# A dense mixture-of-experts layer on one core, rewritten to compute only the chosen pairs of token and expert

## The chip, the core and the metric

The kernel runs on one core of a Trainium2 chip. The metric is the device time of one execution in microseconds (us). The core has a matrix engine (TensorE, PE in the views, with its weight loads in a row of their own, PEld), VectorE (DVE), ScalarE (ACT), GpSimd (POOL) and SyncE (SP), which computes nothing and issues most of the DMAs. The engines run side by side, each through its own list in order, and meet at semaphores.

## What is computed

Two layers over x of shape 2 x 512 x 128, in fp32: 1024 tokens of width H = 128. The first is a mixture of E = 8 experts, of which each token uses two; the second is a filter over time that acts on each channel alone, followed by a fixed rotation of groups of four channels. Cut to what matters:

```
xn     = rms_w * x * rsqrt(mean(x*x) + 1e-6)
gate   = xn @ wg_W + wg_b + (genre @ gg_W + gg_b)
w, i   = top_k(softmax(gate), 2)                     # two of eight experts per token
cw     = sum(one_hot(i, 8) * w)                      # weight of each expert, 0 where it isn't chosen
h1     = relu(x @ W1[e] + b1[e])                     # 128 -> 256
h2     = relu(h1 @ W2[e] + b2[e])                    # 256 -> 256
out_e  = h2 @ W3[e] + b3[e]                          # 256 -> 128
x1     = x + sum_e(out_e * cw[e])
y      = x1 + rotate(filter(x1))                     # linear in a token's channels: x1 @ mix
```

## The kernel before

It is dense: every expert is computed for every token. The work is cut into 16 units, one for each expert and each half (batch) of 512 tokens, with the tokens in the columns. A unit is two products of layer 1, four of layer 2 and two of layer 3, each 128 rows deep, 128 wide and 512 columns long. Each of these is made of three passes of type fp32r: both operands are split into a high part, rounded to fp32r, and a low part that is the rest, and the passes are high times high, high times low and low times high (`product`, L645 to L647). So PE runs 16 x 24 passes of 512 columns. The splitting is work for ACT and DVE: ACT writes the relu twice (L377 as fp32 and L380 as fp32r), DVE subtracts them (L479); the weights are split too (L365, L474). The weight of an expert is multiplied into layer 2's output on DVE (L492), so that layer 3 can add all experts up in two PSUM banks, `acc[0]` and `acc[1]`, one for each half. For the first two experts the weights are not there yet, so their results are kept apart (`plain`) and weighted later.

The order of the work is written by hand in each engine's block. Weights are loaded once per expert, 512 KB each, into four buffers by SP. The routing (top two of eight) is a chain of small instructions on DVE (L548 to L592), of 128 x 64 elements each, laid between large ones. POOL makes the rotation matrix `mix` by some 18 tiny instructions that wait for one another (L320 to L340), then the power -0.5 that gives 1/rms (`rinv`, L343). At the end `finish` multiplies x1 by `mix`, ACT and DVE copy the result out of PSUM, and five DMAs store it.

At the start PE runs nine products of zeros (`WARM_UP`, L722), so that it is at speed when the data come.

Of the kernel before, what the change touches and what calls it, by code (L numbers as in the profile page):

```python
# [28 lines left out]
F32 = mybir.dt.float32  # L29
F32R = mybir.dt.float32r  # L30
BF16 = mybir.dt.bfloat16
ACT = mybir.ActivationFunctionType
# [3 lines left out]
P = 128  # L36
# [7 lines left out]
UNITS = E * B  # L44
STACK = (0, 32, 64)
# [9 lines left out]
W_HALF = W_COLS // 2  # L55
WARM_UP = 9
PLAIN = 2
RAW, SPLIT = 4, 3
# [11 lines left out]
def moe_rotate(nc, x, x_t, small, gate_rows, weights, biases, b3, out):  # L70
    cw_dram = nc.dram_tensor("cw_dram", [E, T * P], F32, kind="Internal").ap()
    part_dram = [nc.dram_tensor(f"cw_part{i}_dram", [E, T * P], F32, kind="Internal").ap() for i in range(2)]

    ctx = ExitStack()
    with ctx:
# [10 lines left out]
        x_hi = sb("x_hi", [P, B, S], F32R)  # L86
        x_lo = sb("x_lo", [P, B, S], F32R)
        x_tok = sb("x_tok", [P, T, H])
        x_sq = sb("x_sq", [P, T, H])
        zero = sb("zero", [P, 1], BF16)  # L90
        sm = sb("sm", [P, SMALL_COLS])
        gr = sb("gr", [B * (G + 2), 1 + B * E])
        bias = sb("bias", [P, E, 2 * MC])

        b3_raw = sb("b3_raw", [P, H])
        b3_parts = sb("b3_parts", [P, H], F32R)
        cw_parts = sb("cw_parts", [P, T * P], F32R)

        w_raw = [sb(f"w_raw{i}", [P, W_COLS]) for i in range(RAW)]
        w_hi = [sb(f"w_hi{i}", [P, W_COLS], F32R) for i in range(SPLIT)]  # L100
        w_lo = [sb(f"w_lo{i}", [P, W_COLS], F32R) for i in range(SPLIT)]
        cw_all = [sb(f"cw_all{e}", [P, T * P]) for e in range(E)]

        h1 = [sb(f"h1_{b}", [P, MC, S]) for b in range(B)]
        h1_hi = [sb(f"h1_hi{b}", [P, MC, S], F32R) for b in range(B)]
        h1_lo = [sb(f"h1_lo{b}", [P, MC, S], F32R) for b in range(B)]
        z2 = [sb(f"z2_{b}", [P, MC, S]) for b in range(B)]
        h2_hi = [sb(f"h2_hi{b}", [P, MC, S], F32R) for b in range(B)]
        h2_lo = [sb(f"h2_lo{b}", [P, MC, S], F32R) for b in range(B)]
        plain = [sb(f"plain{u}", [P, S]) for u in range(B * PLAIN)]  # L110
        base = [sb(f"base{b}", [P, S]) for b in range(B)]
        x1T = sb("x1T", [P, B, S])
        out_sb = sb("out_sb", [P, B, S])

        minus_half = sb("minus_half", [P, T])
# [10 lines left out]
        first = sb("first", [P, T, E])  # L126
        rest = sb("rest", [P, T, E])
        chosen = sb("chosen", [P, T, E])
        total = sb("total", [P, T])
        scale = sb("scale", [P, T])  # L130
        cw = sb("cw", [P, E, T])
        cw_rows = sb("cw_rows", [E * T, P])
        cw_rows_hi = sb("cw_rows_hi", [E * T, P], F32R)
        cw_rows_lo = sb("cw_rows_lo", [E * T, P], F32R)
# [16 lines left out]
        ps1 = [pb(f"ps1_{c}") for c in range(MC)]  # L151
        ps2 = [[pb(f"ps2_{b}_{m}") for m in range(MC)] for b in range(B)]
        acc = [pb(f"acc{b}") for b in range(B)]

        gate_ps = acc[1][:, 0:T * E].rearrange("p (t e) -> p t e", e=E)
        gbias_ps = acc[1][:, T * E:T * E + B * E]
        cwT_ps = acc[0][0:E * T, 0:P]
        ps_unit1 = ps2[1]  # L160

        PIECES = [(0, 0, 2, ps1[0]), (0, 2, 2, ps1[1]), (1, 0, 2, ps2[0][0]), (1, 2, 1, ps2[0][1]), (1, 3, 1, ps2[1][0])]
# [9 lines left out]
        x_tok_in = [sem(f"x_tok_in{b}") for b in range(B)]  # L172
        w0_in = [sem(f"w0_in{i}") for i in range(3)]
        small_in = sem("small_in")
        gr_in = sem("gr_in")
        b3_in = sem("b3_in")
        raw_in = [sem(f"raw_in{i}") for i in range(RAW)]
        bias0_in = sem("bias0_in")
        bias_in = sem("bias_in")
        cw_in = [sem(f"cw_in{e}") for e in range(E)]  # L180
        cw_out = sem("cw_out")
        part_out = sem("part_out")
        part_in = sem("part_in")
# [3 lines left out]
        parts_zeroed = sem("parts_zeroed")  # L187
        b3_zeroed = sem("b3_zeroed")
        b3_parts_done = sem("b3_parts_done")
        x_sq_1_done = sem("x_sq_1_done")  # L190
        x_hi_0_done = sem("x_hi_0_done")
        x_hi_1_done = sem("x_hi_1_done")
        x_lo_done = sem("x_lo_done")
        wg_ready = sem("wg_ready")
        gate_done = sem("gate_done")
        rms_step = sem("rms_step")
        rinv_done = sem("rinv_done")
        route = sem("route")
        exp_done = sem("exp_done")
# [4 lines left out]
        part_split = sem("part_split")  # L204
        w_hi_done = sem("w_hi_done")
        w_lo_done = sem("w_lo_done")
        l1_done = sem("l1_done")
        h1_act = sem("h1_act")
        h1_lo_done = sem("h1_lo_done")
        l2_done = sem("l2_done")  # L210
        plain_act = sem("plain_act")
        z2_done = sem("z2_done")
        h2_hi_done = sem("h2_hi_done")
        h2_lo_done = sem("h2_lo_done")
        l3_done = sem("l3_done")
        plain_out = sem("plain_out")
        base_step = [sem(f"base_step{b}") for b in range(B)]
        mix_done = sem("mix_done")
        x1_done = sem("x1_done")
        fin_done = sem("fin_done")  # L220
        out_ready = sem("out_ready")
        last_ready = sem("last_ready")
        pool_order = sem("pool_order")

        tokens = x.rearrange("b (t p) h -> p (b t) h", p=P)
        PLAIN_U = B * PLAIN

        block = ctx.enter_context(nc.Block())


        def split_count(e, part):

# [605 lines left out]
```

## Time and profile before

| what | value |
|---|---|
| device time, median of 3 runs | 103.54 us (103.46 to 103.73) |
| the profiled execution's own time | 104.04 us |
| its span, first to last instruction | 102.2 us |
| PE busy | 98.0 us, 96% |
| DVE busy | 79.6 us, 78% |
| ACT busy | 75.9 us, 74% |
| POOL busy | 12.6 us, 12% |
| DMA moved | 10.37 MB |

The time is what the device counts for an execution; the span is what the profile's instructions cover, so 1.84 us of the profiled execution lie around the span. That execution was 0.50 us above the median. A busy PE is one with a record open; since the records of successive products overlap, the pitch from start to start tells what a product costs, not its length.

### The profile page before, as it was taken

To read this page: it belongs to the slowest core of one execution; us is meant where nothing else is said; L and a number is where in the kernel's file an instruction comes from. 1 tells how busy PE (TensorE), PEld (TensorE's weight loads), DVE (VectorE), ACT (ScalarE), POOL (GpSimd) and SP (SyncE) were. 2 spreads that over 40 slices of the span, in tenths; PEclk is the share of its full clock that TensorE was granted. 3 is DMA by queue.
4 is the path that set the end of the run, shared out by engine and by line. 5 is a ranking of instruction groups with operands and counts; after the bars stand their busy time and mean duration, and the time that the engine had idled before them with its cause. 6 is when DMAs were issued, how large, how long until landed. Compare 5 with 4: busy or idle time off the path is not lost.

```text
span 102.2 us, 1377 instructions
## 1 busy us (share of the span) xinstructions
PE 98.0 (96%) x430; PEld 77.6 (76%) x430; DVE 79.6 (78%) x134; ACT 75.9 (74%) x135; POOL 12.6 (12%) x30
## 2 busy tenths in 40 slices
PE   6999999999999999999999999999999999999980
PEld 2488888885888888888888888868887688878770
DVE  0448987998664969697997969696997969699940
ACT  3469999999999969685939576785939586784250
POOL 5188887000000000000000000000000000000000
PEclk9999999999999999999999999999999999999998
DMA  2999930000018999577000000000000000000016
GB/s 58 328 309 289 380 127 0 0 0 6 3 59 313 327 402 409 224 292 298 19 0 0 0 0 0 0 0 0 0 0 0 6 0 0 3 0 0 0 29 176
DMA packets 6654, 10.37 MB, mean 101 GB/s; under 512 B 1672, under 2 KB 4320, under 8 KB 6648
## 3 DMA queue, kind: packets, MB, share of 16 engines
q1 hardware_dynamic: 6216, 9.84, 27.8%
q10 hardware_dynamic: 432, 0.46, 1.3%
q8 instruction: 3, 0.05, 0.2%
q14 instruction: 3, 0.02, 0.1%
HBM read 9.67 MB, written 0.62 MB: 101 GB/s over the span
## 4 chain that ended last, share of the span: by engine, by line
DVE 32%; PE 32%; ACT 25%; issue 8%; DVEq 0%; POOL 0%; ACTq 0%; POOLq 0%
DVE z L492 10%; DVE h_lo L498 8%; DVE h_lo L479 7%; ACT h_hi L380 6%; PE ps L645 6%; PE ps L646 5%; PE ps L647 5%; ACT h L377 5%; ACT h_hi L396 4%; PE acc L722 4%; ACT z L388 3%; DVE w_lo L474 3%; DVE plain L512 3%; DVE base L517 2%; ACT h_hi L391 2%
## 5 line engine op out<-in xcount | busy, mean ns | idle before, releaser
L396 ACT ACTIVATE h_hi<-z 128x512 fp32r<-128x512 f32 x24 | 15.2, 633 | 17.2 <-DVE z L492 17.2
L479 DVE TENSOR_TENSOR h_lo<-h,h_hi 128x512 fp32r<-128x512 f32 x32 | 22.1, 690 | 4.0 <-ACT h_hi L380 3.7
L645 PE MATMUL ps<-h_hi,w_hi 128*128 128x512 f32 x64 | 25.1, 392 | 0.0
L646 PE MATMUL ps<-h_lo,w_hi 128*128 128x512 f32 x64 | 25.0, 391 | 0.0
L647 PE MATMUL ps<-h_hi,w_lo 128*128 128x512 f32 x64 | 24.9, 390 | 0.0
L377 ACT ACTIVATE h<-ps,bias 128x512 f32<-128x512 f32 x32 | 22.9, 717 | 0.9 <-PE ps L734 0.9
L380 ACT ACTIVATE h_hi<-ps,bias 128x512 fp32r<-128x512 f32 x32 | 23.2, 724 | 0.0
L498 DVE SCALAR_TENSOR_TENSOR h_lo<-z,h_hi 128x1024 fp32r<-128x1024 f32 x10 | 12.3, 1226 | 7.8 <-ACT h_hi L396 7.8
L492 DVE SCALAR_TENSOR_TENSOR z<-ps,bias,cw_all 128x512 f32<-128x512 f32 x24 | 17.9, 745 | 0.0
L645 PEld LDWEIGHTS ps<-h_hi,w_hi 128*128 128x128 f32 x64 | 12.0, 188 | 2.7
L647 PEld LDWEIGHTS ps<-h_hi,w_lo 128*128 128x128 f32 x64 | 12.0, 188 | 2.6
L646 PEld LDWEIGHTS ps<-h_lo,w_hi 128*128 128x128 f32 x64 | 12.0, 188 | 2.6
L645 PE MATMUL acc<-h_hi,w_hi 128*128 128x512 f32 x32 | 12.5, 391 | 0.0
L647 PE MATMUL acc<-h_hi,w_lo 128*128 128x512 f32 x32 | 12.5, 390 | 0.0
L646 PE MATMUL acc<-h_lo,w_hi 128*128 128x512 f32 x32 | 12.5, 390 | 0.0
L645 PE MATMUL ps<-x_hi,w_hi 128*128 128x512 f32 x30 | 12.2, 406 | 0.3 <-DVE w_lo L474 0.2
L646 PE MATMUL ps<-x_lo,w_hi 128*128 128x512 f32 x30 | 11.8, 394 | 0.0
L647 PE MATMUL ps<-x_hi,w_lo 128*128 128x512 f32 x30 | 11.8, 394 | 0.0
L474 DVE TENSOR_TENSOR w_lo<-w_raw,w_hi 128x512 fp32r<-128x512 f32 (+1 forms) x17 | 11.1, 653 | 0.0
L365 ACT ACTIVATE w_hi<-w_raw 128x512 fp32r<-128x512 f32 x15 | 10.0, 665 | 0.0
L645 PEld LDWEIGHTS ps<-x_hi,w_hi 128*128 128x128 f32 x30 | 5.6, 187 | 2.4 <-DVE w_lo L474 1.1
L645 PEld LDWEIGHTS acc<-h_hi,w_hi 128*128 128x128 f32 x32 | 6.0, 188 | 1.7 <-DVE h_lo L498 0.3
(99 smaller groups left out, 101.6 us busy)
## 6 DMA issues: line engine op xcount, KB each, us to landing
cw_all<-cw_dram SPq DMA_DIRECT2D x8, 512.0 KB, 6.8
w_raw<-weights SPq DMA_DIRECT2D x7, 512.0 KB, 5.9
x_tok<-x SPq DMA_DIRECT2D x2, 256.0 KB, 4.8
out<-out_sb SPq DMA_DIRECT2D x3, 128.0 KB, 1.9
xT<-x_t SPq DMA_DIRECT2D x1, 256.0 KB, 3.1
xT<-x_t ACTq DMA_DIRECT2D x1, 256.0 KB, 3.7
w_raw<-weights SPq DMA_DIRECT2D x1, 256.0 KB, 4.2
w_raw<-weights ACTq DMA_DIRECT2D x1, 128.0 KB, 3.3
```

Of the source, the lines that this page charges most:

```text
L365: fn(w_hi[i][:, cols], w_raw[e % RAW][:, cols], ACT.Copy).then_inc(w_hi_done, 1)
L377: fn(h1[b][:, c, :], ps[c][:, :], ACT.Relu, bias=bias[:, e, c:c + 1]).then_inc(h1_act, 1)
L380: fn(h1_hi[b][:, c, :], ps[c][:, :], ACT.Relu, bias=bias[:, e, c:c + 1]).then_inc(h1_act, 1)
L396: fn(h2_hi[u % B][:, m, :], z2[u % B][:, m, :], ACT.Relu).then_inc(h2_hi_done, 1)
L474: tt(w_lo[i][:, cols], w_raw[e % RAW][:, cols], w_hi[i][:, cols].bitcast(F32), ALU.subtract).then_inc(w_lo_done, 1)
L479: tt(h1_lo[b][:, c, :], h1[b][:, c, :], h1_hi[b][:, c, :].bitcast(F32), ALU.subtract).then_inc(h1_lo_done, 1)
L492: stt(z2[b][:, m, :], ps2[b][m][:, :], bias[:, e, MC + m:MC + m + 1], cw_all[e][:, b * S:(b + 1) * S], ALU.add, ALU.mult).then_inc(z2_done, 1)
L498: stt(h2_lo[b][:, :, :], z2[b][:, :, :], 0.0, h2_hi[b][:, :, :].bitcast(F32), ALU.max, ALU.subtract).then_inc(h2_lo_done, MC)
L645: mm(out_ps, hi_w, hi_x, start=start, stop=False)
L646: mm(out_ps, hi_w, lo_x, start=False, stop=False)
L647: return mm(out_ps, lo_w, hi_x, start=False, stop=stop)
L722: mm(acc[0][:, :], zero[:, :].to_broadcast([P, P]), zero[:, :].to_broadcast([P, S]), start=True, stop=True)
```

## The change

The new kernel is sparse. Of the 8 x 1024 pairs of expert and token only the 2048 chosen ones are computed. They are sorted by expert: each expert's pairs fill whole tiles of 128, so that 23 tiles are enough for whatever the routing says, and all 23 always run. Each tile has one expert, whose number is only known at run time: SP loads the number into a register and fetches that expert's 512 KB of weights, for every tile anew, into eleven buffers. Products are plain fp32 now, with no split.

- **Routing.** DVE finds the two experts of a token as before, now with every step waiting for the last. PE counts ranks by triangular products (`rank_ps`), DVE turns them into a slot (tile and row) for each pair, POOL turns the ends of the experts into each tile's expert number (`expert_i`) and one-hot, and PE makes a table of each tile's biases.
- **Fetching x.** The x of tiles 0 to 3 is brought in by one-hot matrices that DVE writes (`early_pair`) and fp32r products on PE (`early_turn`). For the others PE finds the list of tokens in each tile from one-hots of the rows (`rows`, `find_pairs`), POOL gathers their rows of x from HBM by an indirect DMA for each tile (`gather`), and PE transposes them (`turn`).
- **Taking y back.** The results of tiles 0 to 12 are weighted and scattered by 13 indirect DMAs from POOL to a table of pairs in HBM (`store`), which SP loads back and PE adds to `acc` (`add_scattered`). The results of tiles 13 to 22 are split in two fp32r parts and multiplied by one-hot matrices of all 1024 tokens (`way_back` on DVE, `bring_back` on PE).
- `acc` starts with x itself and the biases of layer 3. The end (product with `mix`, copies, stores) is as before, in four pieces.

The diff, cut to its core:

```diff
-UNITS = E * B
+TILES = (PAIRS + E * (P - 1)) // P
+EARLY = 4
+LATE = 10
+AHEAD = 5
+WEIGHTS = 11
+SCATTERED = TILES - LATE
...
+            sp.dma_start(y_dram.rearrange("(p r) h -> p (r h)", p=P), y_all[:, :, :, :].rearrange("p k t h -> p (k t h)")).then_inc(y_zero_out, 16)
+            sp.wait_ge(expert_done, 1)
+            for j in range(TILES):
+                if j >= WEIGHTS:
+                    sp.wait_ge(l3_done, j - WEIGHTS + 1)
+                elif j == 7:
+
+                    sp.wait_ge(x_rows_in[EARLY], 16)
+                e = sp.value_load(expert_i[j:j + 1, 0:1], min_val=0, max_val=E - 1)
+                sp.dma_start(w[j % WEIGHTS][:, :], weights[bass.ds(e, 1), :, :]).then_inc(w_in[j % WEIGHTS], 16)
+            sp.wait_ge(y_out, 16 * SCATTERED)
...
+            pool.wait_ge(ms_done, 1)
+            tt(rinv[:, :], ms[:, :], minus_half[:, :], ALU.pow).then_inc(rinv_done, 1)
...
+            pool.wait_ge(ends_done, 1)
+            then(nc.gpsimd.tensor_scalar(past[:, :], ends[:, :], row[:, 0:1], None, ALU.is_le))
...
+            pool.wait_ge(rows_ready, 2)
+            for j in range(EARLY, EARLY + AHEAD):
+                gather(j)
+            pool.wait_ge(y_zero_out, 16)
+
+            for j in range(SCATTERED):
+                store(j)
+                for g in range(EARLY + AHEAD + 2 * j, min(EARLY + AHEAD + 2 * j + 2, TILES)):
+                    gather(g)
...
+            act.wait_ge(const_step, 8)
+            fn(column_b[:, :], column[:, 0:P], ACT.Copy).then_inc(column_b_done, 1)
...
+            def early_pair(g, c):
+                for t in range(2):
+                    ts(early_01[g][:, c, t, :], column_b[:, :], early_row[:, c, 2 * g + t:2 * g + t + 1], None, ALU.is_equal).then_inc(early_done, 1)
+
+            def rows(n0, n1):
+                for n in range(n0, n1):
+                    ts(in_row[:, n, :], column_b[:, :], slot_row[:, n:n + 1], None, ALU.is_equal).then_inc(rows_done, 1)
...
+            def way_back(i, part, parts):
+
+                at = slice(part * T * P // parts, (part + 1) * T * P // parts)
+                ts(back[i][:, at], column[:, at], token_row[:, SCATTERED + i:SCATTERED + i + 1], None, ALU.is_equal).then_inc(back_done[i], 2 // parts)
...
+                if j == TILES - 2:
+                    for b in range(B):
+                        dve.wait_ge(y_in[b], 16 * K)
...
+            early_turn(0)
+            pe.wait_ge(bias_done, 1)
+            layer1(0)
+            layer2(0)
+            for j in range(1, TILES):
+                layer1(j)
+                if EARLY <= j < TILES - 1:
+                    turn(j + 1)
+                if j != EARLY:
+                    layer3(j - 1)
+                if j == 1:
+                    early_turn(1)
+                if j == 2:
+                    find_pairs()
+                if j - 2 >= SCATTERED:
+                    bring_back(j - 2)
+                if j == EARLY:
+                    pe.wait_ge(cw_place_done, 1)
+                layer2(j)
+                if j == EARLY - 1:
+                    layer3(j)
+                    find_weights()
+                    turn(EARLY)
+            bring_back(TILES - 2)
+            layer3(TILES - 1)
+            for b in range(B):
+                add_scattered(b)
+            for last in bring_back(TILES - 1):
+                last.then_inc(sum_done, 1)
```

What this does to two engines is shown by the order of their instructions. First PE. Before, in the middle of the program, one half of an expert's layer 3 stands behind a half's layer 2 (`ps2` is a bank of layer 2, the number behind `w_hi` is the buffer):

```order
L645 MATMUL ps2_0_1<-h1_hi0,w_hi1 128x512
L646 MATMUL ps2_0_1<-h1_lo0,w_hi1 128x512
L647 MATMUL ps2_0_1<-h1_hi0,w_lo1 128x512
L645 MATMUL acc1<-h2_hi1,w_hi0 128x512
L646 MATMUL acc1<-h2_lo1,w_hi0 128x512
L647 MATMUL acc1<-h2_hi1,w_lo0 128x512
```

Now, the same engine at step 17, late in the program: two products of layer 1 of tile 17, the transpose of tile 18's x, two of layer 3 of tile 16, the four of `bring_back` for tile 15, and the first of layer 2 of tile 17:

```order
L814 MATMUL bank_1_0<-x_cols1,w6 128x128
L814 MATMUL bank_1_1<-x_cols1,w6 128x128
L801 MATMUL bank_x<-sm,x_rows18 128x128
L836 MATMUL bank_y<-w5,h2_0 128x128 x2
L845 MATMUL acc0<-back2,y_hi2 128x512
L845 MATMUL acc1<-back2,y_hi2 128x512
L848 MATMUL acc0<-back2,y_lo2 128x512
L848 MATMUL acc1<-back2,y_lo2 128x512
L824 MATMUL bank_2_0<-h1_1,w6 128x128
```

Products have become a quarter as long in columns and carry no split, and layer 3 of one tile stands between layers 1 and 2 of the next. Then POOL. Before, `mix` was made ahead of `rinv`, and nothing but the biases of layer 3 came behind:

```order
L338 TENSOR_TENSOR rot<-sm,coef 128x128
L340 TENSOR_TENSOR mix<-rot,sm 128x128
L343 TENSOR_TENSOR rinv<-ms,minus_half 128x8
L347 CAST b_parts<-b_raw 128x128
```

Now, from the end of the same 18 instructions on (`past` to `expert_i` is the expert number of each tile):

```order
L395 TENSOR_TENSOR coef<-part_a,part_b 128x4
L396 TENSOR_TENSOR rot<-sm,coef 128x128
L398 TENSOR_TENSOR mix<-rot,sm 128x128
L402 TENSOR_SCALAR past<-ends,row 128x8
L403 TENSOR_TENSOR past<-past 128x4
L404 TENSOR_TENSOR past<-past 128x2
L405 TENSOR_TENSOR expert_f<-past 128x1
L406 TENSOR_SCALAR expert_i<-expert_f 128x1
```

`rinv` has moved ahead of the 18 instructions for `mix`, and the five that give the expert numbers stand behind them.

## Rows read from the trace of the kernel before

**Rows 1.** The page: span, and busy time of each engine with its share and instructions.
```profile
span 102.2 us, 1377 instructions
PE 98.0 (96%) x430; PEld 77.6 (76%) x430; DVE 79.6 (78%) x134; ACT 75.9 (74%) x135; POOL 12.6 (12%) x30
```

**Rows 2.** Windows: stretch and its length, busy time (instructions) of each engine, clock, DMA, GB/s.
```profile
2.00:3.00 1.00, 1.00 (x4) 0.32 (x3) 0.00 (x0) 0.93 (x1) 0.01 (x1) 1.00 0.80 258
3.00:5.00 2.00, 2.00 (x6) 0.90 (x5) 1.15 (x3) 0.55 (x2) 0.27 (x1) 1.00 1.08 335
6.50:97.30 90.80, 90.31 (x401) 72.95 (x400) 76.12 (x127) 71.88 (x127) 9.59 (x18) 1.00 0.26 93
35.00:37.00 2.00, 2.00 (x10) 1.64 (x9) 1.56 (x3) 1.10 (x3) 0.00 (x0) 1.00 1.03 418
```

**Rows 3.** Timeline of PE: start, length, instruction; warm-up, then two passes in mid-kernel.
```profile
0.88 4.02 PE L722 MATMUL acc<-zero 128*128 128x512 bf16 x9 [0.88 <-POOL zero L312]
...
63.14 0.39 PE L645 MATMUL ps<-x_hi,w_hi 128*128 128x512 f32 x1
63.37 0.39 PE L646 MATMUL ps<-x_lo,w_hi 128*128 128x512 f32 x1
```

**Rows 4.** Timeline of the end, all engines: last passes, sum, product with mix, copies, store.
```profile
96.49 0.69 DVE L631 TENSOR_TENSOR x1T<-acc,base 128x512 f32<-128x512 f32 x1
97.21 0.40 PE L647 MATMUL acc<-h_hi,w_lo 128*128 128x512 f32 x1
97.44 1.95 PE L713 MATMUL ps<-mix,x1T 128*128 128x128 f32 x16
97.64 0.76 DVE L635 TENSOR_TENSOR x1T<-acc,base 128x256 f32<-128x256 f32 x2 [0.46 <-PE acc L647]
98.08 1.45 ACT L458 ACTIVATE out_sb<-ps 128x256 f32<-128x256 f32 x4 [2.23 <-PE ps L713]
99.43 0.29 DVE L638 COPY out_sb<-ps 128x128 f32<-128x128 f32 x1 [1.03 <-PE ps L713]
99.98 0.53 SPq L299 DMA_DIRECT2D out<-out_sb  x1
```

**Rows 5.** Timeline of POOL: a large memset, then the chain for mix, and rinv.
```profile
1.05 0.96 POOL L315 MEMSET cw_parts<- 128x1024 f32 x1
5.34 0.20 POOL L320 TENSOR_TENSOR q_sq<-sm 128x4 f32<-128x4 f32 x1
8.88 0.53 POOL L330 TENSOR_TENSOR right<-sm 128x4 f32<-128x4 f32 x1
13.88 0.47 POOL L340 TENSOR_TENSOR mix<-rot,sm 128x128 f32<-128x128 f32 x1
14.45 2.03 POOL L343 TENSOR_TENSOR rinv<-ms,minus_half 128x8 f32<-128x8 f32 x1
```

**Rows 6.** Timeline of DVE: first x, a reduction, routing steps with and without a wait.
```profile
3.82 0.43 DVE L520 CAST x_hi<-xT 128x512 fp32r<-128x512 f32 x1 [3.82 <-DMA xT<-x_t]
10.50 0.67 DVE L533 TENSOR_REDUCE ssq<-x_sq 128x4 f32<-128x512 f32 x1
16.59 0.23 DVE L548 TENSOR_TENSOR logit<-acc,rinv 128x64 f32<-128x64 f32 x1 [0.49 <-POOL rinv L343]
16.84 0.22 DVE L551 TENSOR_TENSOR logit<-logit,acc 128x64 f32<-128x64 f32 x1
21.57 0.22 DVE L573 TENSOR_TENSOR rest<-rest,top 128x64 f32<-128x64 f32 x1
21.70 0.22 DVE L575 TENSOR_REDUCE total<-prob 128x8 f32<-128x64 f32 x1
```

**Rows 7.** DMAs: a load of x, the issue of one weight load, landing times of four.
```profile
xT<-x_t SPq DMA_DIRECT2D x1, 256.0 KB, 3.1
30.17 0.43 SPq L267 DMA_DIRECT2D w_raw<-weights  x1
DMA to landing us min/median/max: 3.3/5.3/8.4
```

More of the change, by code:

```diff
@@ L136, in moe_rotate @@
+        h2 = [sb(f"h2_{i}", [P, MC, P]) for i in range(2)]
+        y = [sb(f"y{i}", [P, H]) for i in range(SCATTERED)]
+        y_all = sb("y_all", [P, K, T, H])
+        y_sum = x_sq
+        x1T = sb("x1T", [P, T, P])
+        out_sb = sb("out_sb", [P, T, H])
         q_sq = sb("q_sq", [P, QC + 2])
@@ new lines, in _ @@
+            then(tt(picked[:, :, :, :], mask[:, :, :, :], place[:, :, :].unsqueeze(1).to_broadcast([P, K, T, E]), ALU.mult))
+            with nc.allow_low_precision(reason="one whole number under 4096 and zeros are added: exact"):
+                then(reduce(slot[:, :], picked[:, :, :, :].rearrange("p k t e -> p (k t) e"), AX.X, ALU.add))
+            ts(slot_tile[:, :], slot[:, :], 7, None, ALU.logical_shift_right).then_inc(route, 1)
+            ts(slot_row[:, :], slot[:, :], P - 1, None, ALU.bitwise_and).then_inc(route, 1)
@@ new lines, in _ @@
+            for c in range(4, T):
+                early_pair(1, c)
+            hidden(1, 0)
+            rows(0, 7)
+            hidden(1, 1)
+            rows(7, K * T)
+            hidden(2, 0)
+            dve.wait_ge(pair_done, 1)
+            then(ts(pair_hi[:, :], pair_ps[:, TPAD:], -float(P), float(EMPTY), ALU.mult, ALU.add))
+            then(tt(pair_row[:, :], pair_hi[:, :], pair_ps[:, 0:TPAD], ALU.add))
+            ts(token_row[:, :], pair_row[:, :], T * P - 1, None, ALU.bitwise_and).then_inc(rows_ready, 2)
@@ new lines, in _ @@
+            pe.wait_ge(above_done, 1)
+            pe.wait_ge(chosen_done, 1)
+            flat = chosen[:, :, :].rearrange("p t e -> p (t e)")
+            mm(rank_ps, above[:, :], flat, start=True, stop=False)
+            for s in range(1, T + 1):
+                last = mm(rank_ps[:, s * E:], ones[:, :], flat[:, 0:(T + 1 - s) * E], start=False, stop=s == T)
+            last.then_inc(rank_done, 1)
+            pe.wait_ge(cw_done, 1)
+            nc.tensor.transpose(cwT_ps, cw[:, :, :].rearrange("p t e -> p (t e)"), ident).then_inc(cwT_done, 1)
@@ new lines, in _, with early_turn @@
+            last.then_inc(bias_ps_done, 1)
+            def early_turn(g):
+                pe.wait_ge(x_lo_done, B)
+                if g >= 1:
+                    pe.wait_ge(x_early_done, g)
+                for c in range(T):
+                    pe.wait_ge(early_done, 2 * (g * T + c) + 2)
+                    for part in (x_hi, x_lo):
+                        last = mm(bank_x[:, 0:2 * P], part[:, c, :], early_01[g][:, c, :, :].rearrange("p t c -> p (t c)"),
+                                  start=c == 0 and part is x_hi, stop=c == T - 1 and part is x_lo)
+                last.then_inc(early_turned, 1)
```

973 lines of the change are left out of this document (485 added, 488 removed).

## The prediction

> **What bounds the kernel now.** I read the busy times first: PE is busy 98.0 of 102.2 us, the others under 80% [rows 1]. The windows say the same of the middle: from 6.5 to 97.3 us PE is busy 90.31 of 90.80 us with 401 records, at a granted clock of 1.00 [rows 2]. Then the timeline, for the price of a pass: two passes of 512 columns start 0.23 us apart [rows 3]. So the 16 x 24 passes alone are 384 x 0.23 = 88 us. The reader should see that nothing waits: the kernel is as long as its passes, plus some 6 us of start and 5 us of end.
>
> The change attacks that number. So the question is not whether PE's work shrinks but what then becomes the bound, and I go through the new program stage by stage along the chain that ends last.
>
> **Prices.** An fp32 product of 128 columns is two records. Eight of them at the end take 1.95 us as 16 records, the last some 0.27 long, so 15 pitches in 1.68 us: 0.112 us a record, 0.224 a product [rows 4]. A pass of fp32r with 512 columns is 0.23 [rows 3]. A handover from PE to DVE is 0.20 us (the last pass starts at 97.21, its columns are through at 97.44, DVE starts at 97.64); DVE's copy of 128 columns is 0.29; from DVE's end (96.49 + 0.69 = 97.18) to PE's next product at 97.44 is 0.26 [rows 4]. Together a handover with the vector work in it is 0.75 us. A small DVE step costs 0.25 us if it waits for the one before it (16.59 to 16.84) and 0.13 if not (21.57 to 21.70) [rows 6].
>
> **Stage A, until tile 0's first product.** Four loads of x, 1.05 MB, come first; at 258 GB/s from 2 to 3 us and 335 from 3 to 5 [rows 2] they are in at about 5.3. ACT's first instruction waits until POOL has made eight constants. Two memsets and iotas of about 1 us each (a row of 1024 took 0.96 [rows 5]) and an indirect DMA put that at 5.2 us. ACT then copies, rounds and squares, some 1.7 us (one small instruction and two as long as DVE's reduction), DVE reduces in 0.67 [rows 6] and scales: the mean squares stand at 7.8 us. `rinv` takes 2.03 [rows 5]: 9.8 us.
>
> From here two chains run side by side. On DVE: 14 waiting steps x 0.25 = 3.5, to 13.4; nine rank products on PE and a handover, 1.6, to 15.0; three steps to the ends of the experts, 15.7; ten more, 2.6 us, to 18.3, where `early_pair` begins: 16 one-hots at 0.13 to 0.20, to 20.4 or 21.5. On POOL: the 18 instructions for `mix` took from 5.34 to 14.35, 9.0 us [rows 5], and now lie between `rinv` and the expert number: 9.8 + 9.0 = 18.8. Five more at the mean of those 18, 0.50, give `expert_i` at 21.3, two more the one-hot at 22.3. So POOL's chain ends last, not DVE's: the routing is hidden by it with some 3 us to spare. A transpose, four products and two copies lead to the bias table; they are 2.6 us until PE is free, 24.9. Only then does `early_turn` stand in line: 16 products of 256 columns, between 0.112 (the 128-column record) and 0.21 (half of the 0.42 at which the warm-up's 512 columns ran, (4.02 - 0.63) / 8 [rows 3]); I take 0.16, 2.6 us, since PE has long been idle: 27.5. A handover with a longer copy: tile 0's first product at **28.4 us**. Its weights, asked for at 21.3, need a register load and an issue (1.3 us; the issue is 0.43 [rows 7]) and 3.3 to 5.3 us to land [rows 7]: at 27 they are hidden too.
> Bounds of A: POOL's instructions of one shape took 0.20 and 0.53 [rows 5]; at 0.20 its chain falls behind DVE's and A ends at 24; with all of `early_turn` at 0.21 and slower landings, at 30.
>
> **Stage B, tiles 0 to 3.** 4 x 8 products are 7.2 us, the second `early_turn` 1.9, `find_pairs` and `find_weights` 16 short products each, 1.2 and 1.2 (bounds 0.06 and 0.112 a product: 1.0 and 1.8). Three handovers lie bare (tile 0 two, tile 4's x one): 2.3. The rest, 0.2, is layer 3 of tile 3 behind its own layer 2. Sum 14.0: tile 4 starts at **42.4**. DVE's 16 more early one-hots and 16 row one-hots, 4.2 to 6.4 us, lie beside this.
>
> **Stage C, steps 4 to 14.** PE: 16 records and the transpose's one, 17 x 0.112 = 1.90 us. Is the handover covered? Behind the first product of layer 1 come the second (0.22), the transpose (0.11) and layer 3 of the tile before (0.45): 0.78 against 0.75. Just so; I add 0.05. Eleven steps x 1.95 = 21.5: **63.9**.
>
> **Stage D, steps 15 to 22.** `bring_back` adds four passes of 512 columns, 4 x 0.23 = 0.92: 2.85 a step, 8 x 2.85 = 22.8: **86.7**. DVE per step: three copies of 0.29 and a one-hot of 1024 columns; the nearest row, a cast of 512 in 0.43 [rows 6], makes it 0.43 to 0.86, at most 1.7 us. Hidden by PE's 2.85; without that cover it would be 1.7 a step.
>
> **Stage E.** One `bring_back` 0.92, layer 3 0.45, eight products 1.8, `bring_back` 0.92: 90.8. Then all four pieces wait for the sum: 0.20 + copy 0.36 (four took 1.45) + 0.26, eight products 1.8, 0.20 and a copy 0.36, and from the last copy's end to the span's end 2.5 as before (99.72 to 102.2) [rows 1, 4]: 5.7. Span **96.5 us**. Around the span lie 1.84 us in the profiled execution, which was 0.50 above the median: 96.5 + 1.84 - 0.50 = **97.8 us**.
>
> What is taken away: all splitting, the loads of broadcast weights, and 88 us of passes. What comes: 23 x 8 x 0.224 = 41 us of products, 9.3 of `bring_back`, and 28 us of front that PE mostly spends waiting, where before it waited 6. The gain of over 30 us on PE is given back by the front, the tail, and the bare waits of stage B.
>
> **Weights.** 23 loads are 12.06 MB. At 418 GB/s [rows 2] that is 29 us from 23 on; even at 258 it is 47, done at 70, while step 22 starts at 84. Hidden by PE in every case I can price.
>
> **The rivals.** (1) **POOL's indirect DMAs are the bound** (slower). POOL issues 19 gathers and 13 scatters, and it can begin only with the token lists: 18 of stage B's products (4.0 us), `early_turn`, `find_pairs` and two bare handovers lie ahead of them, 8.6 us, so at 37 us. The trace has no such instruction. Below stands an issue on SP, 0.43 us [rows 7], above POOL's longest, 2.03 [rows 5]; I take 1.2, the middle. DVE waits for the loaded table in step 21, at 84 us, and from the last scatter to the loaded table are some 6 us (a landing of 3, then 1 MB at 335 to 418 GB/s). So 37 + 32c + 6 = 84 gives c = 1.28: under it nothing, above it 3.2 us for each 0.1. It turns the gain to a loss from c = 1.46 on; at 1.6 the time is 108, at 2.03 it is 122. For it speaks that POOL ran one shape in 0.20 and in 0.53 [rows 5], so something slows it; against it that the wait is 47 us away. The Trainium skill ("SBUF — State Buffer", SBUF: two separate sides) says that GpSimd and VectorE share a pair of ports as an exclusive lock, and that VectorE's two-port instructions keep GpSimd from writing the descriptors of its DMAs; by it the one-hots of DVE would push c up, and no run here shows it yet. The skill ("DMA: Bandwidth & Descriptors", Specifications) puts the first byte of such a DMA at about 1 us; with that as c the sum would stay at 97.8.
> (2) **TensorE runs stages A and B at its half level.** Products of 512 columns stood 0.42 apart in the warm-up, as at 1.2 GHz, and 0.23 later, as near 2.4 [rows 3], the column for the granted clock showing 1.00 at both [rows 2]. PE never rests before, and now rests for most of 8 to 25 us. Then B's 11.5 us of products double, of which the handovers swallow half, and `early_turn` takes 0.8 more: 104. The skill ("TensorE: Matmul & The Clock Gate", Part 1) says that an idle array falls back to half rate.
> (3) **A shorter front**: POOL's chain at 0.20 an instruction: 24 instead of 28.4, 93.4 us.
>
> **How the numbers follow.** The forecast has 0.45 (its own range 94.5 to 102: half of A's bounds, and up to 0.2 us more a step). Rival 1 has 0.30, from 103 to 122, most of it under 111; rival 2 has 0.12 (102 to 106), rival 3 has 0.13 (91 to 95). Below 91.5 I leave 0.06, above 111 0.12. A measurement of this kernel can tell about 0.3% from no change: faster 0.45 + 0.13 + 0.03 of rival 2 = 0.61, slower 0.35, the same 0.04.
>
> **What would show it.** A: `expert_i` near 21 us, with POOL busy without a gap from `rinv` to it, and DVE idle before the first hidden layer. B: tile 4's first product near 42. C and D: starts of layer 1 1.95 and 2.85 us apart. Rival 1: issues of indirect DMAs on POOL over 1.28 us, DVE waiting in step 21 for the table, or `turn` for a gather. Rival 2: fp32 records near 0.21 apart. Wrong above all would be a wait I price at nothing: register loads on SP slower than the tiles, or gathers queued behind weights.

## The result, and the profile after

The changed kernel takes 102.01 us (median of four executions, 100.92 to 103.27) against 103.62 us before (103.46 to 103.73, on the same chip). The program has shorter and longer executions: the ratio, 0.9749 with an interval of 0.972 to 0.9778, compares the shorter ones, while the profiled execution, as those of four experiments below (zeros in the front, paced loads, the new order and the order alone), is one of the longer ones (span 101.1 us, the shortest has 99.1), so the stretches read from it add up to somewhat more than the ratio tells. So the change is faster, by 2.5% or some 2.6 us, where I had forecast 97.8 us, or 5.6%.

The page of the changed kernel: span, busy times, then the slices (40 of 2.53 us each) of PE, of its granted clock, of the DMA engines and their GB/s.

```profile
span 101.1 us, 1971 instructions
PE 86.8 (86%) x589; PEld 76.7 (76%) x589; DVE 58.3 (58%) x182; ACT 33.6 (33%) x95; POOL 50.1 (50%) x85
...
PE   6799238899799998892299999999999999999970
...
PEclk9995975555558999999556999999999999999999
DMA  2968000189990000397999999999431109300006
GB/s 52 305 200 363 0 0 0 28 253 348 410 407 16 0 0 26 60 277 199 395 402 400 399 392 399 400 357 233 54 52 50 49 26 298 101 0 6 0 20 188
```

PE is busy for 11 us less than before [rows 1], and what stands out are two dips. The first, 10 to 15 us and the half clock up to 30 us, is the front I had forecast as mostly waiting. The second, slices 19 and 20 (45.5 to 50.6 us), lies in the middle of the tiles, where I had forecast no wait at all. The windows put numbers to it (columns as in [rows 2]).

```profile
14.00:20.00 6.00, 4.98 (x27) 4.09 (x27) 5.46 (x21) 0.52 (x3) 5.11 (x15) 0.50 0.02 4
20.00:26.00 6.00, 5.74 (x24) 5.42 (x24) 2.17 (x11) 0.84 (x4) 2.26 (x8) 0.50 0.96 309
34.00:46.00 12.00, 11.31 (x104) 9.75 (x103) 8.53 (x31) 5.03 (x16) 6.44 (x7) 1.00 0.33 83
46.00:48.00 2.00, 0.03 (x1) 0.00 (x0) 0.35 (x1) 0.21 (x1) 1.64 (x2) 1.00 0.80 209
48.00:52.00 4.00, 2.09 (x10) 2.09 (x11) 0.72 (x2) 0.28 (x1) 2.93 (x3) 0.51 1.01 397
52.00:56.00 4.00, 4.00 (x26) 4.00 (x25) 1.83 (x6) 1.37 (x4) 2.99 (x4) 0.64 1.02 396
56.00:69.00 13.00, 13.00 (x117) 12.92 (x116) 9.61 (x27) 6.84 (x22) 10.26 (x10) 1.00 1.03 390
```

The timeline of PE shows what it waits for: the rows of tile 7, for their transpose. The first row below is layer 1 of tile 4, the last that of tile 15.

```profile
41.38 0.71 PE L814 MATMUL bank<-x_cols,w 128*128 128x128 f32 x4 [0.37 <-ACT x_cols L486]
...
43.33 0.61 PE L814 MATMUL bank<-x_cols,w 128*128 128x128 f32 x4
...
45.42 0.61 PE L814 MATMUL bank<-x_cols,w 128*128 128x128 f32 x4
49.91 0.47 PE L801 MATMUL bank_x<-sm,x_rows 128*128 128x128 f32 x1 [3.88 <-DMA x_rows<-x,token_row]
50.18 1.06 PE L836 MATMUL bank_y<-w,h 128*128 128x128 f32 x4
51.03 1.92 PE L824 MATMUL bank<-h,w 128*128 128x128 f32 x8
52.74 1.06 PE L814 MATMUL bank<-x_cols,w 128*128 128x128 f32 x4
...
55.66 0.61 PE L814 MATMUL bank<-x_cols,w 128*128 128x128 f32 x4
...
69.15 0.61 PE L814 MATMUL bank<-x_cols,w 128*128 128x128 f32 x4
```

Layer 1 of tiles 6, 7 and 8 starts at 45.42, 52.74 and 55.66, where two steps of 1.90 us would have taken 3.80 of these 10.24: 6.4 us are lost here. The transpose comes at 49.91 instead of 45.87, which is 4.0. What follows runs at the half level of 1.2 GHz (0.51 and 0.64 in the windows; eight products take 1.92 us instead of 1.06) and takes 5.75 us from the transpose to tile 8 instead of 3.35, which is the other 2.4. From 55.66 on a step is 1.90 us again, and from tile 15 on 2.83.

Who is late? POOL issued the gather of tile 7 at 41.90, well ahead. The timeline of POOL, gathers of tiles 5 to 8:

```profile
39.39 0.95 POOL L429 DMA_INDIRECT x_rows<-x,token_row  x1 [0.30 <-issue]
40.65 0.95 POOL L429 DMA_INDIRECT x_rows<-x,token_row  x1 [0.30 <-issue]
41.90 0.94 POOL L429 DMA_INDIRECT x_rows<-x,token_row  x1 [0.30 <-DVE y L638]
43.15 0.94 POOL L429 DMA_INDIRECT x_rows<-x,token_row  x1 [0.30 <-issue]
```

The timeline of SP from 36 to 60 us has one row, 13 weight loads, the first behind the wait that the code puts there (`x_rows_in[EARLY]`, tile 4's gather):

```profile
41.37 18.46 SPq L336 DMA_DIRECT2D w<-weights  x13
```

And the times from issue to landing of these four gathers, in that order:

```profile
DMA to landing us min/median/max: 2.6/2.6/2.6
DMA to landing us min/median/max: 3.2/3.2/3.2
DMA to landing us min/median/max: 8.0/8.0/8.0
DMA to landing us min/median/max: 8.7/8.7/8.7
```

The two issued before the weights start land in 2.6 and 3.2 us, the two issued after it in 8.0 and 8.7. That is the theory to be tested: **the gathers queue behind the weight loads on the DMA engines, PE starves, and its rest costs it the full clock on top.** Its rivals: (a) POOL issues too slowly, one indirect DMA in 1.25 us; (b) the loss is TensorE's half level in the front, and the wait in the middle would be made up anyway.

### The profile page after: what moved, and what is told of

Its sections match the earlier page's. It is cut to its first block, busy times and chain, and to the rows that moved or that the text cites. A ratio compares the mean times of both kernels' runs of the same rounds, so it can differ in the third digit from the quotient of the medians.

```text
span 101.1 us, 1971 instructions
## 1 busy us (share of the span) xinstructions
PE 86.8 (86%) x589; PEld 76.7 (76%) x589; DVE 58.3 (58%) x182; ACT 33.6 (33%) x95; POOL 50.1 (50%) x85
## 4 chain that ended last, share of the span: by engine, by line
PE 71%; DMA 13%; DVE 5%; ACT 3%; issue 2%; POOL 2%; SPq 1%; DVEq 0%; ACTq 0%
PE bank L824 21%; PE bank_y L836 11%; PE bank L814 10%; DMA x_rows<-x,token_row 8%; PE bank_x L774 6%; DMA x_tok<-x 5%; PE acc L845 5%; PE acc L848 4%; PE acc L756 4%; PE bank_x L801 2%; POOL rinv L376 2%; PE bank L891 2%; PE bank_y L763 2%; PE acc L854 2%; PE bank_x L785 1%
## 5 line engine op out<-in xcount | busy, mean ns | idle before, releaser
L429 POOL DMA_INDIRECT x_rows<-x,token_row x19 | 18.8, 992 | 20.4 <-DVE token_row L680 15.0
L646 DVE TENSOR_SCALAR h<-bank,bias_tile 128x128 f32<-128x128 f32 x46 | 16.1, 350 | 20.0 <-PE bank L824 11.7
L824 PE MATMUL bank<-h,w 128*128 128x128 f32 x184 | 26.5, 290 | 0.1
L494 ACT ACTIVATE h<-bank,bias_tile 128x128 f32<-128x128 f32 x46 | 16.9, 367 | 28.1 <-PE bank L824 24.1
L824 PEld LDWEIGHTS bank<-h,w 128*128 128x128 f32 x184 | 24.9, 205 | 1.3 <-ACT h L494 0.4
L437 POOL DMA_INDIRECT y_dram<-y,pair_row x13 | 14.2, 1095 | 4.0 <-issue 4.0
L836 PE MATMUL bank_y<-w,h 128*128 128x128 f32 x92 | 15.6, 296 | 0.3 <-ACT h L494 0.3
L836 PEld LDWEIGHTS bank_y<-w,h 128*128 128x128 f32 x92 | 13.3, 208 | 0.7 <-issue 0.5
L814 PE MATMUL bank<-x_cols,w 128*128 128x128 f32 x76 | 12.1, 284 | 0.4 <-ACT x_cols L486 0.4
L814 PEld LDWEIGHTS bank<-x_cols,w 128*128 128x128 f32 x76 | 10.5, 199 | 0.6 <-ACT x_cols L486 0.6
```

Source lines behind the costliest of these rows:

```text
L429: nc.gpsimd.indirect_dma_start(x_rows[j][:, :], None, tokens, bass.IndirectOffsetOnAxis(ap=token_row[:, j:j + 1], axis=0)).then_inc(x_rows ...
L437: nc.gpsimd.indirect_dma_start(y_dram, bass.IndirectOffsetOnAxis(ap=pair_row[:, j:j + 1], axis=0), y[j][:, :], None, bounds_check=PAIRS - ...
L494: fn(h[j % 2][:, 0, :], ps[0][:, 0:P], ACT.Relu, bias=bias_tile[:, MC * layer, j:j + 1]).then_inc(mine, 1)
L646: ts(h[j % 2][:, 1, :], ps[1][:, 0:P], bias_tile[:, MC * layer + 1, j:j + 1], 0.0, ALU.add, ALU.max).then_inc(mine, 1)
L814: mm(bank_1[c][:, 0:P], w[j % WEIGHTS][:, W1_AT + c * P:W1_AT + (c + 1) * P], cols, start=True, stop=True).then_inc(l1_done, 1)
L824: last = mm(bank_2[m][:, 0:P], w[j % WEIGHTS][:, at:at + P], h1[j % 2][:, c, :], start=c == 0, stop=c == MC - 1)
```

## The experiments

All ratios are to the kernel before, with their 95% intervals; times worked out from them are the ratio times 103.62 us, by which the changed kernel itself stands at 0.9749 or 101.0. Two experiments whose ratios are under some 0.007 apart can't be told apart.

**No wait ahead of tile 7's weights.**

```diff
-                elif j == 7:
-                    sp.wait_ge(x_rows_in[EARLY], 16)
```

> The one edit: SP no longer waits for tile 4's gather before it asks for the weights of tile 7, so that the loads 7 to 10 go out right behind the first seven. Theory (the gathers of tiles 7 and 8 are held up by the weight loads that SP issues at 41.4 us and after, and PE's rest of 3.9 us then costs it the full clock): the loads 7 to 10 are through before the token lists exist, PE rests at most 1 us for tile 7's rows, the granted clock stays at 1.00 from 34 us on, and some 4.5 of the changed kernel's 101.0 us go: 96.5 us, 95 to 98.5. Rival a (POOL issues the gathers too slowly, one in 1.25 us): PE still waits for tile 7's rows, 101. Rival b (the loss lies in the half clock before 30 us, and the wait is made up later): 101.

Measured: 0.9525 (0.9485 to 0.9565). Some 2.3 us come back, half of what I expected, and neither rival allows it. The rest is still there in another shape: weights now fill the DMA engines from 34 to 42 us (share 0.97, the second last number), so the first gathers land in 4.0 to 4.4 us instead of 2.6 to 3.2, PE waits 1.07 us for tile 4's rows and 0.24 for tile 5's, and the clock falls all the same, to 0.62.

```profile
34.00:42.00 8.00, 6.24 (x61) 5.10 (x57) 4.72 (x18) 2.32 (x8) 4.27 (x5) 1.00 0.97 334
42.00:46.00 4.00, 3.76 (x22) 3.76 (x22) 1.77 (x6) 1.47 (x5) 3.08 (x4) 0.62 0.41 142
```

**The wait put off to tile 8's gather.**

```diff
-                    sp.wait_ge(x_rows_in[EARLY], 16)
+                    sp.wait_ge(x_rows_in[EARLY + AHEAD - 1], 16)
```

> The one edit: SP waits for tile 8's gather instead of tile 4's before it asks for tile 7's weights. Theory: the gathers of tiles 4 to 8 each land within 2.6 to 4 us of their issue (the last at about 46.5 us) and PE's wait for x rows is gone, but tile 7's weights, asked for at 46.5 and needed at 47.2, are now late by some 3 to 5 us, so that the time stays at 101, 100 to 103. Rival a (POOL's issue): tile 7's rows still come near 49.9 us, the wait for x rows stays as it is.

Measured: 0.9659 (0.9609 to 0.9709), 100.1 us. The landing of the gathers of tiles 5 to 8, in order:

```profile
DMA to landing us min/median/max: 2.5/2.5/2.5
DMA to landing us min/median/max: 2.4/2.4/2.4
DMA to landing us min/median/max: 3.1/3.1/3.1
DMA to landing us min/median/max: 2.7/2.7/2.7
```

With the weights out of the way every gather lands in 2.4 to 3.1 us, from the same issues 1.25 us apart: rival (a) falls here. PE's timeline has the wait that took its place, layer 1 of tile 7 at 49.58 instead of 46.53, for its weights ("issue" is here a wait that the view has no releaser for):

```profile
45.64 1.06 PE L824 MATMUL bank<-h,w 128*128 128x128 f32 x8
49.58 0.68 PE L814 MATMUL bank<-x_cols,w 128*128 128x128 f32 x4 [2.88 <-issue]
```

**Loads 7 to 10 at once, those from 11 on behind tile 8's gather.**

```diff
                 if j >= WEIGHTS:
                     sp.wait_ge(l3_done, j - WEIGHTS + 1)
-                elif j == 7:
-                    sp.wait_ge(x_rows_in[EARLY], 16)
+                    if j == WEIGHTS:
+                        sp.wait_ge(x_rows_in[EARLY + AHEAD - 1], 16)
```

> The loads 7 to 10 go out at once, and the loads from 11 on wait for tile 8's gather, so that the DMA engines carry no weights while the gathers of tiles 4 to 8 run. Theory: these gathers land within 4 us of their issue, PE doesn't wait for rows or weights from tile 4 on, and the time is 96 us, 95 to 98, by 0 to 1 us below that of the kernel in which only the wait ahead of tile 7's weights is taken out. Rival a: PE still waits for tile 7's rows, 101. Rival b: 101.

Measured: 0.9574 (0.9523 to 0.9625), 99.2 us, against 95 to 98 expected. The gathers of tiles 5 to 8 land in 2.5 to 3.0 us and the clock stays at 1.00 through them. But the loads that were held back then start together, and the same wait appears four tiles later, for tile 11's rows, whose gather takes 5.5 us:

```profile
53.17 0.61 PE L813 MATMUL bank<-x_cols,w 128*128 128x128 f32 x4
55.48 0.33 PE L800 MATMUL bank_x<-sm,x_rows 128*128 128x128 f32 x1 [1.69 <-DMA x_rows<-x,token_row]
```

So the stall follows the burst of weights, wherever the burst is put.

**The wait kept, PE kept at work in it.**

```diff
             def turn(j):
+                if j == 7:
+                    for n in range(17):
+                        mm(acc[0][:, :], zeros, zero[:, :].to_broadcast([P, S]), start=False, stop=False)
                 pe.wait_ge(x_rows_in[j], 16)
```

> The wait stays, but PE is kept at work in it: 17 bf16 products of zeros, 512 columns each (0.23 us at full clock, 3.9 us together), added to the sums ahead of the wait for tile 7's rows. Theory (the rest costs PE its full clock on top of the wait itself): the granted clock stays at 1.00 from 46 to 56 us, the steps of tiles 7 and 8 take 1.90 us instead of 2.9, and 1 to 2.5 us go: 98.5 to 100. If the half level after the wait has another cause, or costs nothing: 101.

Measured: 0.9565 (0.9526 to 0.9603), 1.9 us less than the changed kernel though no transfer was moved forward. PE spends 45.35 to 49.07 on zeros, and what follows runs at full level, tiles 7 and 8 1.90 us apart:

```profile
45.35 3.88 PE L798 MATMUL acc<-zero 128*128 128x512 bf16 x17
49.07 0.27 PE L804 MATMUL bank_x<-sm,x_rows 128*128 128x128 f32 x1
49.18 0.61 PE L839 MATMUL bank_y<-w,h 128*128 128x128 f32 x4
49.62 1.06 PE L827 MATMUL bank<-h,w 128*128 128x128 f32 x8
50.52 0.61 PE L817 MATMUL bank<-x_cols,w 128*128 128x128 f32 x4
...
52.42 0.61 PE L817 MATMUL bank<-x_cols,w 128*128 128x128 f32 x4
```

So the clock has a price of its own: PE worked through the wait, and 1.9 us came back. How the loss divides between clock and wait this run doesn't settle. In its profile the gather of tile 7's rows, issued at 41.12, landed 5.7 us later, at 46.79, not 8.0:

```profile
DMA to landing us min/median/max: 5.7/5.7/5.7
```

So PE would have waited here only some 1.5 us, and the zeros kept it 2.3 us longer than the rows did. The wait thus differs between executions, and the 4.0 us are those of one. The zeros took 3.7 us and still gained 1.9; by this estimate wait and clock together cost the changed kernel some 5.6 us.

**Zeros in the front.** Products of zeros as above, in PE's rests from 10.8 to 29 us.

```diff
+            fill(12)
             pe.wait_ge(above_done, 1)
...
+            fill(4)
             pe.wait_ge(expert_01_done, 1)
...
+            fill(1)
             pe.wait_ge(bias_in, 16)
...
+                    if g == 0 and c >= T // 2:
+                        fill(1)
                     pe.wait_ge(early_done, 2 * (g * T + c) + 2)
...
             early_turn(0)
+            fill(2)
             pe.wait_ge(bias_done, 1)
             layer1(0)
+            fill(2)
```

> Only the front is touched: products of zeros (512 columns, added to the sums) fill PE's rests from the identity products at 10.8 us to tile 0's first handover: 12 ahead of the wait for the chosen experts, 4 ahead of the wait for the expert of each tile, 1 ahead of the bias products, one for each of the last four blocks of the first early_turn, 2 on either side of tile 0's layer 1. It measures my second rival, TensorE at half level in the stages A and B. If the rests are what takes the full clock: the b3 products take 1.9 instead of 3.8 us, the bias products 0.9 instead of 2.0, early_turn(0) ends with VectorE's one-hots at 22.5 instead of 25.9, tile 4 starts some 4 us earlier, and as the gathers start earlier by the same, the time falls from 0.975 of the kernel before to 0.935 (97 us; 0.925 to 0.95). If the clock falls all the same, or the fill stands in the way: 0.97 to 0.985.

Measured: 0.9572 (0.9521 to 0.9623): a gain of 1.8 us, under half of the expected one. In the profiled execution the fill did not hold the clock:

```profile
14.00:20.00 6.00, 4.48 (x31) 3.03 (x32) 5.46 (x22) 0.27 (x1) 5.05 (x16) 0.80 0.00 0
20.00:26.00 6.00, 5.98 (x24) 5.09 (x22) 2.52 (x12) 1.02 (x3) 2.54 (x9) 0.50 0.94 319
```

The b3 products took 2.2 us instead of 3.8, but the bias products 2.03 as before, and then the clock was at half; in this execution the zeros, now 0.4 us each, held up `early_turn(0)` and tile 0 started at 28.6 instead of 26.4. Where the measured gain comes from, this profile doesn't show; in that of front and middle together, below, the same zeros did keep the clock.

**Weights at the pace of the gathers**, and then also the sums of the table a step later.

```diff
                 if j >= WEIGHTS:
                     sp.wait_ge(l3_done, j - WEIGHTS + 1)
-                elif j == 7:
-                    sp.wait_ge(x_rows_in[EARLY], 16)
+                    sp.wait_ge(x_rows_in[j - 3], 16)
```

> The loads 7 to 10 go out at once, and each load j from 11 on waits for the gather of tile j - 3, so that the weights come at the pace of the gathers. Theory of the gathers queued behind weights: PE waits less than 0.5 us in all for x rows from tile 4 on. But POOL's chain (13 scatters and 19 gathers, one in 1.3 us from 37 us on) then ends last: VectorE waits in step 21 for the loaded table, some 2 us, and the time is that of the two kernels with the first two gates, 0.952 to 0.957 of before (98.5 to 99.7 us). If POOL's chain isn't the next bound: 0.935.

Measured: 0.9503 (0.9435 to 0.9571). The time is about what I expected, the reason is not: in the profile PE still waits twice for rows, 3.3 us in all, and VectorE not at all for the table. Nor can the ratio be told from the 0.9525 of the kernel without the wait: that pacing is better than simply dropping the wait isn't shown.

```diff
-                if j == TILES - 2:
+                if j == TILES - 1:
                     for b in range(B):
                         dve.wait_ge(y_in[b], 16 * K)
```

> The kernel with paced loads, and the sums of the loaded table moved by one step, from step 21 into step 22. If POOL's chain is the next bound: VectorE's wait for the table falls to 0 to 0.5 us, and the time by 1 to 2 us against the paced loads alone, to 0.935 to 0.945 of before. If it isn't: no change, or 0.5 us more for the two sums of 0.69 us that then stand ahead of the last tile's copy.

Measured: 0.9386 (0.9333 to 0.9439), 97.3 us. The step from 0.9503 is 1.2 us, and the two intervals just touch. That the table was close to being the next bound can be read where PE came early to step 21: VectorE waits there for the loaded table for 0.9 us in the kernel without the wait ahead of tile 7, and here, in the one with load 11 held back (its list of waits: waiting engine and tile, what it waited for, us, times, longest):

```profile
DVE x_sq L709 <- DMA y_all<-y_dram: 1.0, 1, 1.0
```

In the kernel with late sums no such wait is left; that of the next experiment, which gets there sooner, has 0.4 us of it again.

**Front and middle together**: the zeros in the front, paced loads, late sums.

> Filled front, paced loads and late sums together. If the three losses (half clock in the front, the gathers behind the weights, POOL's chain) are separate: 0.975 less 0.04 for the front and 0.035 for the rest, 0.90 of before (93.5 us; 0.89 to 0.915). If they overlap, as when the front's gain only moves the wait for the gathers: 0.93 to 0.94.

Measured: 0.931 (0.923 to 0.9389). The gains overlap more than they add up: the zeros kept the clock this time (0.94 from 20 to 26 us), but tile 4 starts at 39.85 us, only 0.4 before that of the paced loads with late sums (40.25), and PE waits 1.24 us for tile 5's rows.

**A new order of the front, without zeros.** PE's products for b3 go into the handovers of tiles 0 and 1, VectorE writes early what it wrote late, and `find_pairs` comes ahead of tile 1's layer 3 (cut):

```diff
-            for c in range(T):
-                mm(acc[c // TB][...], b3_blocks[:, c, :], cw_rows[:, :], start=False, stop=False)
...
-            early_turn(0)
+            early_turn(0, 0, 2)
+            bias_products()
+            early_turn(0, 2, T)
+            b3_part(0, 3)
             pe.wait_ge(bias_done, 1)
             layer1(0)
+            b3_part(3, 6)
             layer2(0)
...
+            for c in range(0, 4):
+                early_pair(1, c)
             dve.wait_ge(bias_done, 1)
             hidden(0, 0)
-            for c in range(0, 4):
+            for c in range(4, T):
                 early_pair(1, c)
             hidden(0, 1)
-            for c in range(4, T):
-                early_pair(1, c)
+            rows(0, 7)
             hidden(1, 0)
-            rows(0, 7)
+            rows(7, K * T)
             hidden(1, 1)
-            rows(7, K * T)
...
```

> Paced loads and late sums as before, and a new order of the front without any products of zeros: PE's 16 b3 products (3.8 us at half level) leave the path ahead of the expert number and go into the handovers of tiles 0 and 1; two of the eight blocks of early_turn(0) stand ahead of the bias products; VectorE writes four blocks of the second pair's one-hots before tile 0's first hidden layer instead of resting 5.6 us, and the row one-hots ahead of tile 1's second; the pairs are looked for ahead of tile 1's layer 3. Theory: bias products from 19.5, tile 0 starts at 24 to 25 instead of 26.4, tile 4 and the token lists 2 to 3 us earlier, and since POOL's chain starts with them, the end too: from 0.939 (the kernel with paced loads and late sums) to 0.91 to 0.92 of before. If the front is no bound (rows of x or POOL's chain still end last): 0.935 to 0.945.

Measured: 0.9226 (0.9172 to 0.928), 1.7 us under the paced loads with late sums and a little short of what I expected: by the times, the front was a bound of its own. The profile doesn't show how: in it the front runs at half level, and tile 0 starts at 26.60, not at 24 to 25.

The same with zeros:

```diff
+            fill(12)
             pe.wait_ge(above_done, 1)
...
+            fill(8)
             pe.wait_ge(expert_01_done, 1)
```

> The same new order with 12 products of zeros from 10.8 us to the wait for the chosen experts and 8 behind the transpose of the weights of the pairs, to about 18.5 us. If the rests of the front take TensorE's full clock, and these products keep it: the bias products and early_turn(0) run at full level, tile 0 starts 1 to 1.5 us earlier than without them, 0.90 to 0.91. If the clock falls all the same (as it did with the fill in the old order in the profiled execution): as without fill, or up to 1 us more.

Measured: 0.9264 (0.9193 to 0.9335): no gain. The 12 products held up the rank products from 13.9 to 15.2 us, and the bias products (2.06 us) were followed by records at half level again.

And the new order without the paced loads and the late sums (the diff of the order, applied to the changed kernel):

> The new order of the front alone, with the weight loads and the sums as the change has them. The token lists come 2 to 3 us earlier, but so does all that needs rows, and the load of tile 7's weights still starts with tile 4's gather. Theory (the gathers queue behind the loads 7 to 10): tile 7's rows are as late against its turn as before, a wait of 3 us or more stays, and the time is 0.975 less only what the front gives, 0.95 to 0.96. If instead the late token lists were the cause of the wait: it goes, 0.915 to 0.93.

Measured: 0.9469 (0.9413 to 0.9525), between the two answers; in the profile PE runs the front at half level to 38 us and then waits 1.69 and 0.41 us for rows. Between the two this run decides nothing. But the order alone is worth 2.9 us, as much as the paced loads alone (2.5), and the two with the late sums 5.4: a part of what either gains is the same.

**The best of these.** Paced loads, late sums and the new order, with the zeros set otherwise:

```diff
-            fill(12)
+            fill(6)
...
-            fill(8)
+            fill(10)
...
-            early_turn(0, 0, 2)
             bias_products()
-            early_turn(0, 2, T)
+            early_turn(0, 0, T)
...
-            for c in range(0, 4):
+            for c in range(0, 5):
                 early_pair(1, c)
```

> The new order of the front with the fill cut so that it stands in nobody's way: 6 products of zeros instead of 12 ahead of the wait for the chosen experts (the 12 held the rank products up by 1.2 us, from 13.9 to 15.2), 10 instead of 8 ahead of the expert number, all blocks of early_turn(0) behind the bias products (two of them ahead of these waited 0.7 us for VectorE), five blocks of the second pair's one-hots ahead of tile 0's hidden layer. Paced loads and late sums as before. If the front is the bound that is left: 1 to 1.5 us less than with 12 and 8, 0.91 of before (94.5 us; 0.90 to 0.92). If the front's gain is eaten by a later wait (rows of x, the table): 0.92 to 0.93, as both orders without and with the longer fill gave.

Measured: 0.9131 (0.9078 to 0.9183), median 95.45 us. It beats both kernels, and the new order without zeros by 1.0 us; which of its changes did that isn't shown. Tile 4 starts at 39.28 us, and the clock is at 1.00 from 26 us on:

```profile
20.00:26.00 6.00, 6.00 (x30) 5.62 (x30) 4.03 (x21) 0.64 (x2) 2.40 (x8) 0.72 0.92 319
26.00:30.00 4.00, 4.00 (x31) 3.52 (x30) 3.01 (x16) 1.10 (x3) 0.00 (x0) 1.00 1.02 388
```

Its list of waits from 40 us on has this one for rows on PE:

```profile
PE bank_x L809 <- DMA x_rows<-x,token_row: 1.2, 1, 1.2
```

## Why the prediction was wrong

The sign was right; the size was not. By the stages of the prediction, in the profiled execution (span 101.1 against 96.5 forecast, +4.6):

- **Stage A, tile 0's first product at 28.4 us: measured 26.42, -2.0.** The POOL chain was the term most off: 5.9 us for `mix` instead of 9.0, `expert_i` at 17.9 instead of 21.3, since 11 of its 18 instructions took 0.19 or 0.20, the lower price [rows 5], as in rival 3. PE gave part of that back: I hadn't priced the b3 products, 3.8 us ahead of the transpose of the expert numbers, which held it up by 0.7 (from 18.66 to 19.34); of the bias products there are eight and not four, and they took 2.0; and `early_turn(0)` ran at the half level, 0.213 us a product, 3.8 instead of 2.6.
- **Stage B, 14.0 us: measured 14.96, +1.0.** Tile 0 and layer 1 of tile 1 ran at half level, the rest at full.
- **Stage C, eleven steps of 1.95: this is the step that failed.** From tile 4 (41.38) to tile 15 (69.15) it is 27.8 us instead of 21.5, +6.3. The price of a step was right (1.90). Missing were the wait of 4.0 us for tile 7's rows and the 2.4 us at half level after it. The prediction weighed the weights only by whether they come in time for PE ("Hidden by PE in every case I can price"), and let them flow from 23 us on without a stop, though the diff shows that the eighth waits for tile 4's gather. They came in time; but they stopped after seven, began again at 41.37, just when the gathers were under way, and held those up, which the text named in its last sentence and gave no price. The 6.3 us are those of the profiled execution; by the ratio the whole kernel is 3.2 us over the forecast.
- **Stages D and E: 32.6 us forecast, measured 32.0.** A step is 2.83 us instead of 2.85.
- **Rival 1, POOL's indirect DMAs.** One takes 0.94 to 1.02 us, some up to 1.47, and 0.30 us lie between two: a pitch of 1.25 to 1.32 for most, 1.34 on average, where I took 1.2 and put the threshold at 1.28. VectorE didn't wait for the table, as stage C had made PE late; where PE came sooner the wait is there (0.9 and 1.0 us). It did not decide, but it was near, as the working said, and late sums brought 1.2 us.
- **Rival 2, half level in stages A and B.** It came, up to 30 us, but together with a shorter POOL chain, so that tile 4 was 1 us early all the same.

The total is nearer to the forecast than its terms are: the 2.0 us of stage A, which only rival 3 had, hide a third of what stage C lost, and that was luck.

The theory stands for the wait (gathers land in 2.4 to 3.1 us without weights and in 5.7 to 8.7 behind a burst of them; held-back weights move the stall) and for the clock (1.9 us from the zeros in the wait). That the gathers queue, and aren't slowed in another way, is not shown. Rival (a) is refuted by the wait put off to tile 8's gather. Rival (b) is refuted as the whole cause, not as a cause: the reordered front gave 1.7 us on top of the other changes and 2.9 alone. The paced loads stand at 98.5 us, by 103.62, and with late sums at 97.3: the loss against the forecast is then gone, 1.2 us of it by the sums, which are not part of the step that failed.

Two rules of the Trainium skill can be held against these runs. The Trainium skill, "DMA: Bandwidth & Descriptors" (Queues, rings and completion order), says that a DMA engine takes turns between the queues it has work for, packet by packet. In the trace a weight packet carries 4 KB and lasts 0.16 us (median), and a gather puts two packets on each engine; an estimate by that rule has it delayed by about 0.3 us. The runs here show 3 to 6 us, so the measurement decides; by what mechanism the gathers lose more than their turns is open. The Trainium skill, "SBUF — State Buffer" (SBUF: two separate sides), says that VectorE and GpSimd lock each other out of the ports they share, as cited in the prediction. The trace agrees in part. Scatters issued while VectorE writes a one-hot of 1024 columns took 1.22 to 1.27 us, one 1.47, those between them 0.98 to 1.01, but a gather at 69.47 us that overlaps such a one-hot took 1.01: at most 0.5 us, and not each time. It shows on VectorE too: two of the first sixteen one-hots of 128 columns took 0.80 and 0.41 us instead of 0.20, beside two elementwise instructions of POOL, at 18.63 and 19.42 us, that lasted 0.83 and 0.45.

## What to carry to other kernels

A transfer that is hidden itself may still hold up a small one that isn't: price each gather by what else is on the DMA engines when it is issued, and look for the burst that a wait releases. A wait put elsewhere mostly moves the stall: put off to tile 8's gather it brought 0.9 us, taken out 2.3. What helped most here was to let loads start before the gathers do. And a rest on PE can cost twice, once as the rest and once as the half clock after it, so filling it with harmless products can pay: 1.9 us in the middle here, nothing with twelve and eight of them in the reordered front, where they stood in the way.

## What the runs showed of the hardware

- A DMA share of 1.00 doesn't mean full rate: from 44 to 46 us the engines of the changed kernel were busy throughout and moved 195 GB/s, later 390 to 400. Single packets of the weights lasted up to 1.9 us there, against the 0.16 that is usual; why, no run shows.
- Not every rest takes the full clock. After 3.88 us the changed kernel ran at half level, and after 1.07 and 0.24 us in the kernel without the wait the clock was 0.62 over the next 4 us; but after 1.69 us (load 11 held back) and 1.24 us (front and middle together) it stayed at 1.00.
- Eight bias products of 24 columns, with 8 rows of weights, took 2.01 to 2.06 us in every run, at a granted clock of 0.50 (the changed kernel) and of 0.94 (front and middle together) alike: the clock doesn't set what these products cost.
- An fp32r product of 256 columns took 0.213 us at half level and 0.12 at full, and one fp32 product of 128 columns 0.22 at full, as forecast.
- VectorE wrote a one-hot of 128 x 128 in fp32r in 0.20 us and in bf16 in 0.16, start to start, where POOL didn't hold it up, within the 0.13 to 0.20 of the prediction.
- The kernels with paced loads, and with late sums as well, have the same front; yet four records of tile 0's layer 1 took 1.19 us in the profile of the one and 0.68 in that of the other. When the clock comes back isn't set by the program alone, and what else sets it is open.
